# Attention and experts on one core: the transposed maxima sent between the q parts and the k parts of a stack

## The diff under test

In each unit SyncE issued all six parts of the stack of unit u + 3 and then the maxima of unit u + 1. Now it issues the three q parts (high twice, low), then waits for mT and issues the maxima, and then the three k parts. In the units that load no stack the maxima are sent as before. No other engine's program changes.

```diff
-            def load_stack(v, k, k_first=False):
+            def load_stack(v, k, k_first=False, between=None):
...
                 sp.wait_ge(dve_ql, v + 1)
                 part(32, 1, 3)
+                if between is not None:
+                    between()
                 if not k_first:
                     k_parts()
                     sp.wait_ge(dve_kl, v + 1)
...
                     if not (last and k >= 1):
-                        load_stack(u + 3, k + 3)
-                    if not (last and k == 3):
+                        load_stack(u + 3, k + 3, between=lambda: load_max(u + 1, k + 1))
+                    elif not (last and k == 3):
                         load_max(u + 1, k + 1)
```

## The program it belongs to

```python
xn = _layernorm(x)                                   # x is 32 x 256 x 128, f32
q = (xn @ Wq.T).reshape(b, t, 8, 32)
k = ((xn @ Wkv_down.T) @ Wk_up.T).reshape(b, t, 8, 32)
v = ((xn @ Wkv_down.T) @ Wv_up.T).reshape(b, t, 8, 32)
scores = jnp.einsum('bqhd,bkhd->bhqk', q, k) * scale
attn = jax.nn.softmax(scores, axis=-1)
out = jnp.einsum('bhqk,bkhd->bqhd', attn, v).reshape(b, t, 256) @ Wo.T
x = x + out + ffn(xn)                                # one of 8 experts per token
```

## Where the time went without the edit

| | before |
|---|---|
| median of 3 runs, us | 500.51 (499.54 to 500.56) |
| span of the profiled execution, us | 497.2 |
| TensorE busy | 91% |
| VectorE busy | 84% |
| ScalarE busy | 70% |
| GpSimd busy | 76% |
| share of the chain that ended last: PE, POOL, issue, DVE, DMA | 32%, 22%, 16%, 15%, 6% |
| of it the transfer stk<-mT | 4% |

### One profiled run, no edit

The page is one execution under the profiler, slowest core; times in us unless marked ns, Lnnn a source line. Parts: engine busy times, 40 slices in busy tenths (PEclk is TensorE's granted clock), DMA queues, the critical chain, the costliest instruction groups (busy, mean ns, idle before and its releaser), DMA issues.

```text
span 497.2 us, 15095 instructions
## 1 busy us (share of the span) xinstructions
PE 452.1 (91%) x4992; PEld 320.2 (64%) x4992; DVE 415.7 (84%) x883; ACT 345.8 (70%) x861; POOL 377.8 (76%) x399
## 2 busy tenths in 40 slices
PE   0868879999989899979999999997999999999996
PEld 0446445666646556558999999984666657656554
DVE  5997986888899998866888888885898898898985
ACT  3786466787777778757777777765787577677774
POOL 4864387888988988835777777776798888988973
PEclk9875799999999999998999999999999999999999
DMA  7992924466565778697888988845475556755522
GB/s 217 357 241 94 275 71 97 107 140 126 162 179 123 201 224 263 175 243 189 248 266 257 274 257 263 256 134 102 92 152 125 144 114 141 147 128 116 113 79 89
DMA packets 82826, 86.74 MB, mean 174 GB/s; under 512 B 10608, under 2 KB 66384, under 8 KB 82768
## 3 DMA queue, kind: packets, MB, share of 16 engines
q1 hardware_dynamic: 78672, 77.60, 57.8%
q0 software_dynamic: 4096, 8.40, 7.2%
HBM read 38.61 MB, written 22.04 MB: 122 GB/s over the span
## 4 chain that ended last, share of the span: by engine, by line
PE 32%; POOL 22%; issue 16%; DVE 15%; DMA 6%; ACT 4%; SPq 3%; POOLq 1%; ACTq 0%; DVEq 0%
POOL padd L604 12%; PE psum L1268 6%; PE psum L1303 6%; POOL xsort L622 5%; PE psum L1287 5%; DVE negm L1005 5%; POOL padd L657 5%; DMA stk<-mT 4%; PE psum L1345 4%; PE psum L1318 3%; PE psum L1216 2%; SPq L325 2%; DVE padd L890 2%; PE psum L1217 2%; PE psum L1218 2%
## 5 line engine op out<-in xcount | busy, mean ns | idle before, releaser
L739 ACT ACTIVATE prob<-psum 128x512 f32<-128x512 f32 x256 | 150.0, 592 | 91.1 <-PE psum L1287 90.4
L1005 DVE TENSOR_REDUCE negm<-psum 128x2 f16<-128x512 f32 x256 | 170.3, 681 | 41.2 <-PE psum L1268 39.9
L657 POOL TENSOR_TENSOR padd<-prob 128x512 f32<-128x512 f32 x104 | 126.3, 1215 | 34.0 <-ACT prob L739 27.4
L1268 PE MATMUL psum<-stk 96*128 96x256 f16 x512 | 101.6, 281 | 11.8 <-DVE negm L1005 11.5
L604 POOL TENSOR_TENSOR padd<-xTl,padd 128x512 f16<-128x512 f32 x71 | 82.3, 1159 | 35.8 <-DVE padd L1115 35.8
L1287 PE MATMUL psum<-stk 97*128 97x256 f16 x512 | 97.3, 274 | 6.0 <-DMA stk<-mT 3.9
L809 ACT ACTIVATE xTl<-psum,xn_all 128x128 f32<-128x128 f32 x284 | 81.2, 368 | 27.1 <-POOL padd L604 20.5
L622 POOL DMA_INDIRECT xsort<-xn_all,pos x64 | 69.4, 1085 | 14.1 <-issue 13.5
L1268 PEld LDWEIGHTS psum<-stk 96*128 96x128 f16 x512 | 42.6, 99 | 53.0 <-DVE negm L1005 27.8
L637 POOL DMA_INDIRECT xn_all<-ysort,pos x64 | 65.8, 1029 | 12.9 <-issue 6.5
L1303 PE MATMUL psum<-prob,vt 128*32 128x256 f32 x1024 | 69.0, 387 | 0.0
(11 more groups left out here) (166 smaller groups left out, 881.7 us busy)
## 6 DMA issues: line engine op xcount, KB each, us to landing
stk<-split SPq DMA_DIRECT2D x192, 128.0 KB
xn_all<-wsplit SPq DMA_DIRECT2D x71, 258.0 KB, 4.4
xsort<-oT SPq DMA_DIRECT2D x9, 512.0 KB, 4.4
xTh<-xsort SPq DMA_DIRECT2D x18, 256.0 KB, 4.2
ysort<-xTh SPq DMA_DIRECT2D x18, 256.0 KB, 3.8
out<-acc SPq DMA_DIRECT2D x15, 256.0 KB
acc<-x SPq DMA_DIRECT2D x3, 1024.0 KB, 9.0
xn_all<-W SPq DMA_DIRECT2D x12, 256.0 KB, 3.8
```

The lines of the kernel that those rows point to most:

```text
L657: nc.gpsimd.tensor_tensor(padd[:, bb, hs], prob[:, bb, hs, 0, :], prob[:, bb, hs, 1, :], ALU.add).then_inc(pool_add, 1)
L739: nc.scalar.activation(prob[:, bb, h, :, :].rearrange("p a c -> p (a c)"), bank[st_bank(u, n)], ACT.Exp, scale=SCALE).then_inc(act_exp, 1)
L1005: V.tensor_reduce(negm[:, k % 2, col:col + 2], bank[n % 2].rearrange("p (a c) -> p a c", a=2), AX.X, ALU.max, negate=True).then_inc(dve_ma ...
L1268: ins = mm(bank[n % 2][:, qc * T:(qc + 1) * T], stk[0:96, s, 1, h, t0 + qc * P:t0 + (qc + 1) * P], stk[0:96, s, 0, h, t0:t0 + T], start=Tr ...
```

## Measured

About level: a run takes 0.41% less time than it did.

| | before | after |
|---|---|---|
| median, us | 500.5 (496.92 to 503.03, 20 runs) | 498.15 (496.37 to 500.61, 20 runs) |
| ratio, 95% interval | | 0.9959 (0.9942 to 0.9977) |
| span of the profiled execution, us | 497.2 | 496.6 |
| mean granted clock in it | 0.965 | 0.964 |
| VectorE, share of the chain that ended last | 15% | 18% |

The kernel is faster by 0.41%, which is 2.1 us of 500.5, with an interval of 1.2 to 2.9 us. The two profiled executions differ by only 0.6 us.

A forecast was written before the change was run, and what follows sets the result against it. TensorE, VectorE and GpSimd were taken to limit in turn, the maxima mattering only where TensorE waits for them. 500.5 - 2.0 - 0.8 is 497.7; with some taken up by VectorE, 498.0 us, range 496.3 to 500.3.

The forecast's parts named there:

- The first unit of the second half: Largest wait for the maxima, 2.2 us; sent 1.8 us sooner, they were to give 1.8 to 2.2 us.
- The later waits of 0.2 to 0.7 us: Four waits in ordinary units of the second half; 0.2 us gain each, 0.8 us together, as VectorE works without a gap.
- The first half: GpSimd or VectorE ends last there, so the change should give nothing.
- The k parts' delay: k parts go out some 1 us later, behind the maxima; scores start about 7 us after that, so no cost.
- The strongest way to the other side: Delayed k parts land late; scores wait 0.2 us in some 13 units, giving 502 us, the first unit's gain lost.
- The sum: Whole kernel: 500.5 - 2.0 - 0.8 is 497.7; 498.0 us named, with some taken up by VectorE.

## Afterwards

### Why the prediction was right

The main cause: SyncE issues from one queue in order, and the row of maxima, which TensorE needs first, stood behind three k parts of the stack that it needs a unit later. In the first unit of the second half that made TensorE wait 2.19 us. With the order changed in that unit alone, the stretch of three units that starts with it took 27.93 us where the kernel before took 30.04, and the kernel measured 3.0 us less (1.7 to 4.3), no less than the 2.1 us (1.2 to 2.9) of the whole change. The Trainium skill, "DMA: Bandwidth & Descriptors", in the section "Anatomy of one DMA — SWDGE (gpsimd) path", says that a wait on a semaphore sits on the issuing sequencer and that the DMA engines don't wait. The traces agree: in an ordinary unit of the changed kernel the issue of the q parts ended at 400.26, mT was ready at 401.48, and the k parts behind that wait went out only at 402.12, while the kernel before issued all six parts without a gap.

Point by point:

- The first unit of the second half was to give 1.8 to 2.2 us, since its transfer of maxima would go out 1.8 us sooner. It went out 1.83 us sooner, the wait vanished, and the three units are 2.12 us shorter. Right.
- The later waits of 0.2 to 0.7 us were to give only 0.2 us each, 0.8 together, since VectorE had 0.3 us to spare. The loop behind those three units, up to the last transfer of maxima, is 0.82 us shorter (112.21 to 111.39), but the number was met by luck and the reason failed. Taken two by two, the units with waits of 0.65, 0.29 and 0.20 us gained 0.55, 0.26 and 0.18 us, so these waits came back nearly whole. The pair without a wait gained nothing, and the wait of 0.54 us behind the pairs brought nothing: from there to the last maxima 0.17 us went again. VectorE took back only this last one: TensorE's waits for VectorE ahead of the scores rose there from 0.7 to 1.4 us. In the pairs themselves TensorE is busy for 19.5 of the 19.70 us that they now take, and VectorE for 17.8.
- Nearly all of the loop's gain went again behind the last transfer of maxima, and the prediction had no term for that. From there to the end the changed kernel took 17.39 us and the kernel before 16.64, and the product waited 0.82 us for that transfer, which took 3.45 us from issue to use. This is hardly the wander of one execution: with the order changed in the later units of the second half alone the wait was 0.46 us and the end took 17.15 us, and the three kernels whose loop is as before had no such wait and took 16.60 to 16.66. The kernel that only holds the k parts back lies between, with 0.28 us and 16.95. So it goes with the later k parts of the loop as much as with the earlier maxima; why that last transfer then lands later, though no send near it was moved, is open.
- The first half was to give nothing. With the order changed there alone the kernel took 501.24 us against 500.6, a ratio of 1.0022 with 1 just inside its interval, and no matmul waits for the maxima there in the trace of before or of after.
- The k parts' delay was to cost nothing. It was 1.45 us in an ordinary unit and not 1, and no matmul of the changed kernel waits for the stack's parts. With the k parts held back nearly as long but the maxima still last, the scores had no such wait either; that kernel took 505.2 us, 5.9 us more than before by the ratio, and the trace of its fastest execution has nine waits for the maxima, 8.0 us in all, against five with 3.9 in all. The strongest way to the other side, k parts landing too late, is therefore ruled out for this delay.
- The sum was 2.8 us, and 498.0 us was named; measured are 498.15 us by the median and 2.1 us by the ratio. The traces say how: 2.12 us from the first three units and 0.82 from the loop, less 0.75 behind the last maxima, 2.2 us in all. The kernel with the first unit alone has 2.3 us by the same count, so in these two traces the new order in the loop adds nothing to that of the first unit. With the order changed in the later units alone the kernel measured 1.0 us less (2.1 less to 0.1 more), so the loop's share lies between nothing and about 1 us. That 498.0 came so close rests on the first unit, which was understood, and for the rest on luck.

Two more things stay open. The kernel with the first unit alone measured 3.0 us faster and the full change 2.1 us; the intervals overlap. Between the last transfer of maxima in the first half and the first q part of the second, the experts' stage, the six profiles took 116.9 to 121.0 us. The two longest, 120.2 and 121.0 us, are those of the two kernels that send the maxima of the first half early, and the kernel with that order in the first half alone was 1.1 us slower by the ratio (0.1 less to 2.3 more). So the new order may cost something there, and to keep it in the second half only is worth a trial; one profile each does not show it. And part of the mean gain may be clock: of the four profiled executions that kept a wait of 1.7 to 2.2 us in the first unit, one had the clock at 0.57 behind it and took 1.6 us longer, and of the two without the wait none did. How often that happens was not measured.

### What to carry to other kernels

Where one queue issues in order, give the transfers the order in which they are needed, not the order in which they were grouped: the six parts were needed a unit later than the 4 KB row that stood behind them. Before counting a removed wait as gain, find the pace that the loop has without it, in a stretch that has no such wait: pairs of units took 19.70 us there, so the waits of 0.65, 0.29 and 0.20 us in slower pairs gave back 0.55, 0.26 and 0.18, while one of 0.54 us, in whose place TensorE then waited for VectorE, gave nothing. Then follow the same transfer to the end of the kernel: 0.75 us of this gain was lost again at the last one. And compare such small changes by the same stretch in two traces, which repeats to about 0.2 us in the loop, before comparing whole times, which for the one kernel before lay between 496.9 and 503.0 us.

### What the runs showed of the hardware

A wait of TensorE of about 2.2 us can be followed by a fall of its clock, and need not be: with the same program in that half and nearly the same wait (2.16 and 2.19 us) the granted clock of the 4 us right behind it was 0.57 in one execution, so for the most part at the lower of its two levels (1.2 GHz), and 1.00, the level of 2.4 GHz, in another. The same work took 1.61 us longer there, three quarters of the wait itself. The Trainium skill, "TensorE: Matmul & The Clock Gate", Part 1, says that "the default state is throttled, and activity releases the throttle", which the trace bears out: the clock was back at 1.00 in the next 4 us, when TensorE had worked on without another long wait.

The transfer of the maxima is only 16 by 128 values, 4 KB, and yet 5.07 us passed in the first unit from its issue behind six parts to the product that waited for it, and 3.78 us in an ordinary unit (403.46 to 407.24), where the product waited for it too.
